# Zeros in tiles of their own, group 1 numbered ahead of group 2's sums, and two expert units ahead of the last group's ranks

### Which function is being tuned?

```python
def ffn(x):                                   # x is layer-normed
    probs = softmax(x @ router_w.T)
    top1_w, top1_idx = max(probs), argmax(probs)
    w_scaled = clip(round(weight / 0.5), -1, 1) * scale[:, None]
    for e in range(32):
        y = x @ (w_scaled * expert_masks[e]).T
        out = where(top1_idx == e, y * top1_w, out)
    return out

def attn(x):                                  # x is layer-normed
    gate = sigmoid(x @ Wg + bg); c = sqrt(1 - 0.95)
    mem = scan(m = 0.95 * m + (x @ Wv) * gate * c)   # along the sequence
    return (mem * sigmoid(x @ Wq + bq) * c) @ Wo

x = x + 0.5 * ffn(norm(x))
x = x + attn(norm(x))
x = x + 0.5 * ffn(norm(x))
```

### What does the change do?

The zeros of layer 1 lie in new tiles, `xw_hi` and `xw_lo`, which only layer 1's units use, and GpSimd fills them at the start of the kernel, after the second rstd of the first layer. Layer 0's `xs_hi` and `xs_lo` become views of `xa_hi` and `xa_lo`. Group 1 of layer 1 is numbered, and scattered, ahead of group 2's residual sums, norm and rstd. The units 0 and 1 of layer 1, which belong to wave zero, are put around the last group's transposes and logits: unit 0 ahead of them, unit 1 between them and the last group's ranks. `xt_use(L, q)` gives the place of a unit in the order in which the transposes' PSUM buffers are used.

```diff
@@ -23,6 +23,7 @@
 TEST_TURN = 5
+FIRST_UNITS = 2
 FLAG_TURN = 11
@@ -122,8 +123,9 @@
         low_bits = load[:, 0].rearrange("p k t -> p (k t)").bitcast(BF16)
-        xs_hi = sb("xs_hi", [P, 2, 2 * KC * P], F32R)
-        xs_lo = sb("xs_lo", [P, 2, 2 * KC * P], F32R)
+        xs_hi, xs_lo = (tile[:, 0].rearrange("p k t -> p (k t)").rearrange("p (b c) -> p b c", b=2) for tile in (xa_hi, xa_lo))
+        xw_hi = sb("xw_hi", [P, 2, KC, GT], F32R)
+        xw_lo = sb("xw_lo", [P, 2, KC, GT], F32R)
         one = load[:, :, :, :].rearrange("p b k t -> p (b k t)")
@@ -223,21 +225,24 @@
         uses = GROUPS * [("X", False)] * 2 + [("E", True)] * PAIRS + A
-        XT_EXP = [2 * GROUPS, 0]
+        XT_EXP = [2 * GROUPS]
         XT_ATT, XT_FFN = [XT_EXP[0] + PAIRS], [[], []]
...
             XT_FFN[1].append(len(uses))
-            uses = uses + F
-        XT_EXP[1] = len(uses)
-        uses = uses + [("E", True)] * PAIRS
+            uses = uses + F + (FIRST_UNITS * [("E", True)] if g == GROUPS - 2 else [])
+        uses = uses + (PAIRS - FIRST_UNITS) * [("E", True)]
+
+        def xt_use(L, q):
+
+            if L == 0:
+                return XT_EXP[0] + q
+            return XT_FFN[1][GROUPS - 1] + (q - FIRST_UNITS if q < FIRST_UNITS else q - FIRST_UNITS + 2)
...
             return sum(lo for _, lo in uses[:u])
-
-        LO_EXP = [lo_before(XT_EXP[L]) for L in range(2)]
@@ -277,7 +282,7 @@
                 if c >= SLOTS:
-                    sp.wait_ge(xt_full, XT_EXP[L] + HALF * (c - SLOTS + 1))
+                    sp.wait_ge(xt_full, xt_use(L, HALF * (c - SLOTS + 1) - 1) + 1)
                 i = c % SLOTS
@@ -437,6 +442,10 @@
                 inv_std("F", g, g)
+                if g == 1:
+                    for part in (xw_hi, xw_lo):
+                        pool.tensor_scalar(zeros_between(part), ones_f[:, :].unsqueeze(1).to_broadcast([P, 4 * KC, P]), 0.0,
+                                           None, ALU.mult).then_inc(zeroed, 1)
             pool.wait_ge(filled, 16 * FILLS)
@@ -454,14 +463,10 @@
                     scatter(1, 0)
+                if i == 3:
+                    scatter(1, 1)
                 if 0 <= i - 1 < GROUPS:
                     inv_std("F", GROUPS + i - 1, GROUPS + i - 1)
-                if i == 3:
-                    scatter(1, 1)
-                    pool.wait_ge(pq_ready, KC * GROUPS)
-                    for part in (xa_hi, xa_lo):
-                        pool.tensor_scalar(zeros_between(part), ones_f[:, :].unsqueeze(1).to_broadcast([P, 4 * KC, P]), 0.0,
-                                           None, ALU.mult).then_inc(zeroed, 1)
             scatter(1, 2)
@@ -525,27 +530,27 @@
                 b = q % 2
-                act.wait_ge(xt_full, XT_EXP[L] + q + 1)
+                act.wait_ge(xt_full, xt_use(L, q) + 1)
                 if PAIRS * L + q >= 2:
...
                     act.wait_ge(zeroed, 2)
-                    act.copy(own_halves(xa_hi, b), XT[b][:, :].rearrange("p (m h c) -> p m h c", h=2, c=PW)).then_inc(xt_out, 1)
+                    act.copy(own_halves(xw_hi, b), XT[b][:, :].rearrange("p (m h c) -> p m h c", h=2, c=PW)).then_inc(xt_out, 1)
...
-            def experts(L):
-                round_rows(L, 0)
+            def experts():
+                round_rows(0, 0)
                 for q in range(PAIRS):
                     if q + 1 < PAIRS:
-                        round_rows(L, q + 1)
-                    if L == 0 and q >= ATT_TURN and q < ATT_TURN + 3:
+                        round_rows(0, q + 1)
+                    if q >= ATT_TURN and q < ATT_TURN + 3:
                         round_weight(q - ATT_TURN)
-                    if L == 0 and q in (TEST_TURN, TEST_TURN + HALF):
+                    if q in (TEST_TURN, TEST_TURN + HALF):
                         test_chunk(AHEAD // CHUNK + (q - TEST_TURN) // HALF)
@@ -620,11 +625,16 @@
                     copy_T_ffn(1, 0)
-            for g in range(2, GROUPS):
-                normalise_ffn(1, g)
-                copy_T_ffn(1, g)
+            normalise_ffn(1, 2)
+            copy_T_ffn(1, 2)
+            normalise_ffn(1, 3)
+            for q in range(FIRST_UNITS):
+                round_rows(1, q)
+            copy_T_ffn(1, 3)
+            round_rows(1, FIRST_UNITS)
             exponentials(1)
-            experts(1)
+            for q in range(FIRST_UNITS + 1, PAIRS):
+                round_rows(1, q)
             rounds(1)
@@ -751,12 +761,12 @@
                 b = q % 2
-                dve.wait_ge(xt_out, XT_EXP[L] + q + 1)
+                dve.wait_ge(xt_out, xt_use(L, q) + 1)
                 if L == 0:
...
                 else:
-                    dve.tensor_tensor(own_halves(xa_lo, b), XT[b][:, :].rearrange("p (m h c) -> p m h c", h=2, c=PW),
-                                      own_halves(xa_hi, b), ALU.subtract).then_inc(xt_lo, 1)
+                    dve.tensor_tensor(own_halves(xw_lo, b), XT[b][:, :].rearrange("p (m h c) -> p m h c", h=2, c=PW),
+                                      own_halves(xw_hi, b), ALU.subtract).then_inc(xt_lo, 1)
@@ -772,22 +782,30 @@
-            def experts(L):
-                low_rows(L, 0)
+            def experts():
+                low_rows(0, 0)
                 for q in range(PAIRS):
                     if q + 1 < PAIRS:
-                        low_rows(L, q + 1)
-                    scale_results(L, q)
-                    if L == 0 and 0 <= q - TEST_TURN < PAIRS - AHEAD // 2:
+                        low_rows(0, q + 1)
+                    scale_results(0, q)
+                    if 0 <= q - TEST_TURN < PAIRS - AHEAD // 2:
                         build_weights(AHEAD // 2 + q - TEST_TURN)
-                    if L == 0 and q == FLAG_TURN - 2:
+                    if q == FLAG_TURN - 2:
                         most_low_bits()
-                    if L == 0 and q == ATT_TURN:
+                    if q == ATT_TURN:
                         dve.wait_ge(att_in, 16)
                         dve.tensor_scalar(w_out[:, :, :], w_raw[:, 3], GATE, None, ALU.mult).then_inc(wo_scaled, 1)
-                    if L == 0 and q == FLAG_TURN:
+                    if q == FLAG_TURN:
                         masks_have_low_bits()
                         set_flag(0)
+
+            def units(first, end):
+                if first == 0:
+                    low_rows(1, 0)
+                for q in range(first, end):
+                    if q + 1 < PAIRS:
+                        low_rows(1, q + 1)
+                    scale_results(1, q)
@@ -916,22 +934,26 @@
                 memory(i, 1)
+                if i == 3:
+                    number(1, 1)
                 if i > 0:
...
                     choose(1, 0)
-            number(1, 1)
             add_mem_and_norm(3)
...
             number(1, 2)
+            units(0, FIRST_UNITS - 1)
             choose(1, 3)
+            units(FIRST_UNITS - 1, FIRST_UNITS)
             number(1, 3)
-            top_weights(1)
             too_many(1)
             set_flag(1)
-            experts(1)
+            units(FIRST_UNITS, FIRST_UNITS + 1)
+            top_weights(1)
+            units(FIRST_UNITS + 1, PAIRS)
             rounds(1)
@@ -1046,12 +1068,11 @@
                 b = q % 2
-                u = XT_EXP[L] + q
+                u = xt_use(L, q)
                 if q % HALF == 0:
...
                     pe.wait_ge(xs_in[c % SLOTS], 16 * (CHUNKS // SLOTS * L + c // SLOTS + 1))
-                if q < 2:
-                    pe.wait_ge(xt_out, u - 1)
+                pe.wait_ge(xt_out, u - 1)
                 if lo_before(u - 1) > 0:
@@ -1063,7 +1084,7 @@
                 b = q % 2
-                pe.wait_ge(xt_lo, LO_EXP[L] + q + 1)
+                pe.wait_ge(xt_lo, lo_before(xt_use(L, q) + 1))
                 if L == 0:
@@ -1082,7 +1103,7 @@
                                 at = ((s * KC + k) * 2 + h) * P
-                                for n, part in enumerate((halves(xa_hi), halves(xa_lo))):
+                                for n, part in enumerate((halves(xw_hi), halves(xw_lo))):
                                     ins = pe.matmul(O[b][:, s * D:(s + 1) * D], part[:, b, at:at + P],
@@ -1094,14 +1115,22 @@
-            def experts(L):
-                rows_transposes(L, 0)
+            def experts():
+                rows_transposes(0, 0)
                 for q in range(PAIRS):
                     if q + 1 < PAIRS:
-                        rows_transposes(L, q + 1)
-                    product(L, q)
-                    if L == 0 and q == FLAG_TURN - 1:
+                        rows_transposes(0, q + 1)
+                    product(0, q)
+                    if q == FLAG_TURN - 1:
                         any_low_bits()
+
+            def units(first, end):
+                if first == 0:
+                    rows_transposes(1, 0)
+                for q in range(first, end):
+                    if q + 1 < PAIRS:
+                        rows_transposes(1, q + 1)
+                    product(1, q)
```

(13 more changed lines are left out.)

### What does the profiler show before the change?

How to read it: one execution, slowest core, us unless ns; L and a number is a source line. 1 busy time by engine, 2 the same in 40 slices (tenths; PEclk the granted TensorE clock), 3 DMA queues, 4 the chain that set the end, 5 groups by cost and what they waited for, 6 DMA issues and landing times.

```text
span 249.0 us, 3158 instructions
## 1 busy us (share of the span) xinstructions
PE 165.1 (66%) x1022; PEld 138.2 (55%) x1022; DVE 161.9 (65%) x412; ACT 88.6 (36%) x147; POOL 83.2 (33%) x87
## 2 busy tenths in 40 slices
PE   4994500299678003899999989980579999996000
PEld 3532400289567001588888878760468999996000
DVE  6649897658998436699978665676154555555432
ACT  2874586435625004357535261050512222210000
POOL 1405776000000078860110115059535000471471
PEclk9998555569999855599999997995555999999655
DMA  6999997699965222320000002014712257875664
GB/s 184 344 424 352 417 423 285 210 404 390 381 221 174 84 84 84 84 84 0 3 1 0 0 3 84 0 45 158 242 65 87 84 169 262 244 217 191 216 173 137
DMA packets 26754, 43.64 MB, mean 175 GB/s; under 512 B 2288, under 2 KB 22896, under 8 KB 25072
## 3 DMA queue, kind: packets, MB, share of 16 engines
q1 hardware_dynamic: 23664, 35.04, 39.4%
q0 software_dynamic: 3072, 8.39, 10.6%
HBM read 24.55 MB, written 18.87 MB: 174 GB/s over the span
## 4 chain that ended last, share of the span: by engine, by line
PE 43%; issue 17%; POOL 14%; DVE 11%; DMA 10%; POOLq 2%; ACT 1%; SPq 0%; DVEq 0%; ACTq 0%
PE O L1086 8%; PE O L1075 6%; POOL rows_by_expert L382 6%; PE XT L1061 4%; PE PV L1134 4%; PE PQ L1134 4%; DMA ring<-rows_by_expert 4%; PE PG L1134 4%; POOL work L386 3%; PE O L1147 3%; PE XT L976 2%; PE XT L952 2%; POOL ring L386 2%; PE PV L984 2%; DVE xs_lo L756 2%
## 5 line engine op out<-in xcount | busy, mean ns | idle before, releaser
L382 POOL DMA_INDIRECT rows_by_expert<-xf,row x32 | 31.8, 993 | 23.2 <-DVE row L685 15.0
L1086 PE MATMUL O<-w_exp,xa_hi 128*128 128x256 f32 x128 | 34.7, 306 | 0.5 <-DVE xa_lo L758 0.5
L1061 PE MATMUL XT<-ident,ring 128*128 128x128 f32 x128 | 21.7, 301 | 17.6 <-DMA ring<-rows_by_expert 17.5
L1086 PE MATMUL O<-w_exp,xa_lo 128*128 128x256 f32 x128 | 33.2, 294 | 0.0
L772 DVE TENSOR_TENSOR xf<-O,scale_b 128x512 f32<-128x512 f32 x32 | 22.0, 687 | 16.7 <-PE O L1086 14.4
L386 POOL DMA_INDIRECT ring<-results_by_expert,row x16 | 16.3, 1020 | 48.9 <-issue 48.9
L379 POOL TENSOR_TENSOR rstd<-var_eps,neg_half 128x4 f32<-128x4 f32 x12 | 12.4, 1037 | 49.6 <-DVE var_eps L645 49.5
L386 POOL DMA_INDIRECT work<-results_by_expert,row x16 | 16.0, 1002 | 36.1 <-DMA results_by_expert<-xf 23.4
L1086 PEld LDWEIGHTS O<-w_exp,xa_hi 128*128 128x128 f32 x128 | 26.2, 204 | 0.9 <-DVE xa_lo L758 0.9
L1061 PEld LDWEIGHTS XT<-ident,ring 128*128 128x128 f32 x128 | 16.7, 156 | 17.9 <-DMA ring<-rows_by_expert 17.9
L1086 PEld LDWEIGHTS O<-w_exp,xa_lo 128*128 128x128 f32 x128 | 26.2, 205 | 0.0
(11 more groups left out here) (130 smaller groups left out, 353.0 us busy)
## 6 DMA issues: line engine op xcount, KB each, us to landing
w_mask<-in_masks_T SPq DMA_DIRECT2D x8, 1024.0 KB, 23.5
ring<-rows_by_expert SPq DMA_DIRECT2D x16, 512.0 KB, 6.2
results_by_expert<-xf SPq DMA_DIRECT2D x14, 512.0 KB, 3.8
rows_by_expert<-w_mask SPq DMA_DIRECT2D x4, 1024.0 KB, 12.8
xt<-in_x SPq DMA_DIRECT2D x4, 512.0 KB, 5.8
out_x<-xt SPq DMA_DIRECT2D x8, 256.0 KB, 2.5
work<-in_att_w SPq DMA_DIRECT2D x1, 1024.0 KB, 12.9
results_by_expert<-xf SPq DMA_DIRECT2D x4, 256.0 KB, 2.1
```

Source lines behind the costliest of these rows:

```text
L382: pool.indirect_dma_start(xs_dram, bass.IndirectOffsetOnAxis(ap=row[:, t:t + 1], axis=0), xf[:, t, :], None, bounds_check=LAST_ROW, oob_is ...
L1061: ins = pe.transpose(XT[b][:, at:at + P], xs[:, 2 * m + s, k * P:(k + 1) * P], ident[:, :])
L1086: ins = pe.matmul(O[b][:, s * D:(s + 1) * D], part[:, b, at:at + P], w_exp[:, (2 * (2 * q + s) + h) % E, k, :], start=(h == 0 and k == 0 a ...
```

### What were the times without the change?

| | us |
|---|---|
| median of 3 runs (lowest to highest) | 250.89 (250.43 to 251.58) |
| the profiled execution: its own time | 250.76 |
| the profiled execution: span of the trace | 249.0 |

### What happened to the run time?

The kernel now needs 3.7% less time.

| | before | after |
|---|---|---|
| median of 4 runs (lowest to highest), us | 250.88 (250.43 to 251.58) | 241.61 (241.0 to 242.41) |
| the profiled execution: its own time, us | 250.76 | 241.5 |
| span of the trace, us | 249.0 | 239.8 |

The ratio is 0.963, 95% interval 0.9593 to 0.9666: 9.3 us less, where 4.1 were forecast.

A forecast was written before the change was run, and what follows sets the result against it. The bound was how early the second half's first load can be asked for, at 201.39 us right after unit 3's store. The sum was 250.9 - 4.9 + 0.6 = 246.6 us, stated as 246.8, range 244.8 to 249.6.

The forecast's parts named there:

- unit 8's load is the point to follow: Second expert layer, second half: its first load, asked for near 196.5 instead of 201.39 us, gains 4.9 us, kept to the end.
- Group 3's nmr: End of group 3's norm on VectorE in the second layer: should come near 172 us instead of 175.87.
- The delay of group 2 by the numbering ahead of it: Second layer: group 1's numbering before group 2's sums and scatters before its rstd delay group 2 by an estimated 2.3 us.
- Unit 0 was put at 175.7 us: TensorE, ahead of group 3's logits: starts near 175.7 instead of 188.11 us and takes 3.79 at the 1.2 GHz level.
- The step that failed: Group 3's logits queue behind unit 0, unit 1 precedes the ranks: rows scattered some 3 us later, landing near 196.4 us.
- The load was taken at 5.82 us: First load of the second half of the second expert layer: takes 5.82 us, the time it took before.
- 0.6 us were booked for the fills: Kernel start: fills at about 9.6 to 15.2 us, while VectorE chooses group 0, cost 0.6 us, slack taking most.
- the way to slower: Early fills delay layer zero's scatters 3 us; units 0 and 1 at 1.2 GHz hold group 3's scatters: 253 us; slower 0.06.

### Why the change gained more than twice what was predicted

**The main cause.** The kernel went from 250.88 to 241.61 us because the second wave's first unit (unit 8) starts 9.0 us earlier (198.24 instead of 207.25), and all behind it takes as long as before. Two things stand in front of unit 8, and both moved. Its load was asked for 8.3 us earlier (193.12 us instead of 201.39) and took 0.7 us less (5.08 instead of 5.82). TensorE's work on the first wave came earlier too (unit 0's product at 174.45 instead of 188.11): before, TensorE had waited only 0.14 us for that load (its matmuls end at 207.11, the next start at 207.25), so an earlier load alone would have given next to nothing. The gain comes in two steps. First, the norm of group 3 no longer waits for the scatters and zeros on GpSimd but only for VectorE, which first chooses group 2: its last operation, nmr, is at 170.88 us instead of 175.87, 5.0 us. Second, the stretch from that nmr to unit 8 shrank from 31.4 to 27.4 us, 4.0 us.

**The first step is a queue, not one operation.** In front of group 3's rstd stood group 1's scatters and, behind them, two fills of zeros (5.6 us). Moving the fills alone brought nmr to 170.93 us and the kernel to 244.34. Moving group 1's numbering and scatters alone, with the fills left where they were, brought nmr to 172.81 and the kernel to 246.75 (single runs 244.91 to 249.23). With both moved but the units left behind, nmr stood at 170.87 and the kernel took 244.77: no more than the fills alone. And with the numbering and the units in place, the fills put back cost 0.7 us in the medians (242.28, the runs overlap) and 0.4 us in the traces from group 2's rstd to unit 8. So the parts don't add: each of them clears most of the same wait, and "the fills were worth 6.5 us" and "the fills were worth less than one" are both measured, in different surroundings.

**The second step needs two parts at once.** About 1.0 to 1.7 us of it came in every kernel with an earlier norm, as there the clock had risen by the end of unit 0 and unit 1 took 1.8 to 1.9 us instead of 2.6. The other 2.3 to 3.2 us appear only if wave zero's rows are scattered early and two units stand around the logits of group 3: 26.9 us from nmr to unit 8 with numbering and units, 27.4 in the full change, but 30.3 with the units and a late numbering, since TensorE then waits until 175.2 us for wave zero's first load. Two units pulled forward without the moved zeros and the early numbering were not run. In the chains of the kernel before and of the two with the zeros moved and no unit pulled forward, unit 8's load is asked for only once unit 3 is stored; with the units pulled forward it waits for group 3's scatters instead.

**The prediction, step by step.**

- That unit 8's load is the point to follow, and that it would no longer be bound by unit 3 but by group 3's scatters, held. The prediction left out that TensorE, with units 0 to 7, stood 0.14 us ahead of that load before. It made no difference to the sum, as the pulled units moved TensorE's work by more than the load (9.5 us against 9.0).
- Group 3's nmr was put near 172 us; it came at 170.88, 1.1 us earlier. The delay of group 2 by the numbering ahead of it was estimated at 2.3 us and measured 1.7 (its nmr 162.46 to 164.19).
- Unit 0 was put at 175.7 us with 3.79 us at 1.2 GHz. It took 3.78, but started at 174.45, 1.25 us earlier, most of it from the earlier nmr.
- The step that failed is the next: with unit 0 ahead of the logits and unit 1 behind them, group 3's rows were to be scattered some 3 us later than before and to land near 196.4. The row came only 0.3 us later (186.03 against 185.75), its scatters landed at 193.10, and the load was asked for at 193.12 instead of 196.5: 3.4 us of the error. Of these, 1.25 are the earlier start of unit 0. The other 2.1 are TensorE's work behind unit 0, which was priced too high: from unit 0's start to group 3's top 8.3 us were forecast and 7.6 measured, from the top to the load 12.5 and 11.1. In these stretches the granted clock went from 0.50 (175 to 180 us) to 0.97 (180 to 185 us), so that the logits took 2.1 us (3.5 at 1.2 GHz in the kernel with the zeros and the numbering moved and no unit pulled forward) and unit 1's matmuls 1.9 (3.8 for unit 0 at 1.2 GHz). The prediction gave the 1.2 GHz level for unit 0 and no rise behind it; at which level it took the logits and unit 1 it does not say. Some 0.6 of the 2.1 us is in its addition: before, the last scatter of group 3 began at 190.4 and landed 2.4 us later, at 192.8, and 3 us more are 195.8, not 196.4.
- The load was taken at 5.82 us as before; it took 5.08. 0.7 us of the error.
- 0.6 us were booked for the fills at the start of the kernel. They cost nothing that the trace shows: the first scatter of the first layer stands at 21.66 us against 21.68. 3.4 + 0.7 + 0.6, and 0.2 of rounding up, are 4.9 of the 5.2 us between 246.8 and 241.61.
- Of the way to slower (both units at 1.2 GHz, early fills holding VectorE and the first layer's scatters) only unit 0 at 1.2 GHz came.

That the clock is what unit 0 brings was tried directly: with both units behind the logits, these took 3.48 us and unit 0 3.78, both at 1.2 GHz, group 3's row came 1.8 us later after its nmr, and the kernel took 244.04 us (1.4 us of its distance to 241.61 lie in this stage of the traces). In the Trainium skill, "TensorE: Matmul & The Clock Gate", section "What's actually happening", the two levels are 1.2 GHz for an idle array and 2.4 GHz for one kept busy. The traces agree in part: before, TensorE stood idle for 5.87 us ahead of group 3's transposes and was at 1.2 GHz until about 194 us; after, it worked from 171 us on but for one gap of 1.34 us and was at 2.4 GHz from about 180. But with both units behind the logits, group 3's transposes and logits kept TensorE busy in all of 173.6 to 179.1 us, the clock stayed at 0.50, and unit 0 behind them still ran at 0.50 (181.7 to 185.4 us).

What stays open is how much of the 0.7 us shorter load is owed to its place. The load took 4.6 to 5.1 us in the four kernels in which it followed the scatters' landing and 5.6 to 5.8 us in the three where it followed the store of units 2 and 3. A store of results was under way beside the load in both cases: before, it was asked for 0.5 us ahead of the load (200.88) and landed 4.0 us later, after the change 1.7 us ahead (191.44) and landed 4.8 us later. Nothing was run to tell whether the store is the reason.

### What carries over to other kernels?

Ask of a freed operation what else stands in the same queue in front of the same consumer: two changes that clear one wait don't add, and the second of them is worth what the first has left. Look also at what stands just behind the wait that you remove: here TensorE's own work ended 0.14 us before the load landed, and both had to move. When work is pulled into an idle stretch of TensorE, ask at which of the two clock levels the work behind it will then run: here it was not the level of the old trace. And when units are pulled forward, look at whether their data is there: here they were worth nothing until the scatters in front of them were early too.

### What did the runs show of the hardware?

Small operations of VectorE were sometimes stretched while GpSimd wrote the zeros. In the kernel before, group 2's limit, an operation of 0.16 us, took 1.70 and ended at 172.11 us, with the first fill's end at 172.09; with the fills put back into the changed kernel, var_eps took 1.54 instead of 0.17 and ended at 170.52, with the second fill's end at 170.50. The Trainium skill, "SBUF — State Buffer", section "Who interferes with whom", has VectorE's `tensor_scalar` in a two-port mode and a GpSimd instruction exclude each other for a whole instruction; these two agree, if they ran in that mode, which no trace shows. But in that same kernel nmr took 1.04 us (0.16 otherwise) and ended at 166.04, within a fill that ran to 167.76, and at the start of the kernel after the change the same limit ran within a fill at full speed:

```profile
14.26 0.16 DVE L680 TENSOR_SCALAR limit<-best 128x4 f32<-128x4 f32 x1
```

(the fill ran from 12.75 to 15.51 us). These two don't fit a lock over the whole fill, and no run here tells why.
